# Resampling steps of eight channels, with paired row products and column products in three half-height passes

### What is the reference?

```python
x = conv3x3(x, w, pad=2) + b_conv + bias           # 128 x 66 x 66
x = _sep_pass(x, up_filter, axis=2, up=2, pad=(9, 8), gain=2.0)    # rows up, 12 taps
x = _sep_pass(x, up_filter, axis=3, up=2, pad=(9, 8), gain=2.0)    # columns up
x = jnp.where(x >= 0, x, 0.2 * x) * sqrt(2)
x = _sep_pass(x, down_filter, axis=2, down=2)      # rows down
x = _sep_pass(x, down_filter, axis=3, down=2)      # columns down, 128 x 64 x 64
```

### What was edited?

A step is now eight channels, and there are 16 steps. A row product takes two channels as its stationary side (128 columns), so its output fills 128 partitions and one bank of 504 columns holds eight channels. The high and the low part of that output go to two buffers, `SH` and `SL`, each 128 partitions high, the channels of a pair in the two partition halves. The column products become three passes, upH x SH, upH x SL and upLL x SH, each over 64 rows and for both halves; half a writes bank 2 + a, which no longer alternates by step. The filter's low part is needed in both halves (`upLL`). The leaky ReLU stays two evictions of 504 columns per eight channels; the copy into `Z` takes 512 columns at once. The edge pieces and VectorE's tap sums are laid two to a step.

```diff
@@ -36,9 +36,9 @@
 NR2 = HC // CROWS
 CONV_ORDER = [0, 1, NR2 - 1, NR2 - 2, *range(2, NR2 - 2)]
 TG3 = CROWS // 2
-FIRST_AT, ROWS_AT, COLUMNS_AT = 4, 6, 13
-GC = 4
-NG4 = C // GC
+FIRST_AT, ROWS_AT, COLUMNS_AT = 4, 6, 12
+GC, PC = 8, 4
+NG8 = C // GC
 HEADS, HD = 8, 16
 EPS_BN = 1e-5
 GAIN = float(np.sqrt(2.0))
@@ -112,7 +112,7 @@
             ("gram", CB), ("gdiag", CB), ("den", 4), ("rden", 4), ("dmat", CB), ("alog", CB), ("amax", 4), ("aexp", CB), ("asum", 4))]
         w3H, w3L = sb("w3H", [C, TAPS, C], f32r), sb("w3L", [C, TAPS, C], f32r)
         b3, upm = sb("b3", [C, 3]), sb("upm", [128, UM])
-        upH, upL = sb("upH", [128, UM], f32r), sb("upL", [128, UM], f32r)
+        upH, upL, upLL = sb("upH", [128, UM], f32r), sb("upL", [128, UM], f32r), sb("upLL", [128, UM], f32r)
         upf, dnf = sb("upf", [C, 12]), sb("dnf", [C, 12])
         dnw = sb("dnw", [UM, H])
         wkvc, wkm = sb("wkvc", [C, 2 * C]), sb("wkm", [C, 2 * HEADS])
@@ -176,8 +176,9 @@
         Cn, at = place("Cn", at, [C, EK, EK])
         Yn, at = place("Yn", at, [C, EK, EK])
         En, at = place("En", at, [C, EK, EY])
-        SA, at = place("SA", at, [128, 2, GC * UM], f32r)
-        Yt, at = place("Yt", at, [128, 2, GC * UM])
+        SH, at = place("SH", at, [128, 2, PC * UM], f32r)
+        SL, at = place("SL", at, [128, 2, PC * UM], f32r)
+        Yt, at = place("Yt", at, [128, 2, 2, PC * UM])
         Z, at = place("Z", at, [UM, H, C])
 
         sq3, at = place("sq3", 0, [128, 2, BW])
@@ -635,46 +636,52 @@
                     if G == 0:
                         pe.wait_ge(xt_dve, 2 * NR2)
                     pe.wait_ge(s1_done, max(G - 1, 0))
-                    for c in range(GC):
-                        ps = bank[s][0:H, c * UM:(c + 1) * UM]
-                        pe.matmul(ps, XhS[:, GC * G + c, :], upH[:, :], start=True, stop=False)
-                        last = pe.matmul(ps, XhS[:, GC * G + c, :], upL[:, :], start=False, stop=True)
+                    for k in range(PC):
+                        ps, pair = bank[s][:, k * UM:(k + 1) * UM], XhS[:, GC * G + 2 * k:GC * G + 2 * k + 2, :]
+                        pe.matmul(ps, pair, upH[:, :], start=True, stop=False)
+                        last = pe.matmul(ps, pair, upL[:, :], start=False, stop=True)
                     last.then_inc(s1_ready, 1)
 
                 def up_columns(G, s):
                     pe.wait_ge(s1_done, G + 1)
-                    pe.wait_ge(y_done, max(G - 1, 0))
-                    ps = bank[2 + s][0:UM, 0:GC * UM]
-                    pe.matmul(ps, upH[:, :], SA[:, s, :], start=True, stop=False)
-                    pe.matmul(ps, upL[:, :], SA[:, s, :], start=False, stop=True).then_inc(s2_ready, 1)
+                    pe.wait_ge(y_done, 2 * G)
+                    for n, (up, part) in enumerate(((upH, SH), (upH, SL), (upLL, SH))):
+                        for a in range(2):
+                            half = slice(a * H, (a + 1) * H)
+                            last = pe.matmul(bank[2 + a][0:UM, 0:PC * UM], up[half, :], part[half, s, :], start=n == 0, stop=n == 2)
+                            if n == 2:
+                                last.then_inc(s2_ready, 1)
 
                 def down_columns(G, s):
-                    pe.wait_ge(y_done, G + 1)
                     pe.wait_ge(z_done, max(G - 1, 0))
-                    for c in range(GC):
-                        last = pe.matmul(bank[4 + s][0:UM, c * H:(c + 1) * H], Yt[0:UM, s, c * UM:(c + 1) * UM], dnw[:, :], start=True, stop=True)
+                    for a in range(2):
+                        pe.wait_ge(y_done, 2 * G + a + 1)
+                        for k in range(PC):
+                            c = 2 * k + a
+                            last = pe.matmul(bank[4 + s][0:UM, c * H:(c + 1) * H], Yt[0:UM, s, a, k * UM:(k + 1) * UM], dnw[:, :], start=True, stop=True)
                     last.then_inc(s3_ready, 1)
 
                 up_rows(0, 0)
                 up_rows(1, 1)
                 edge(0, 8)
                 up_columns(0, 0)
-                for G in range(NG4 - 2):
+                for G in range(NG8 - 2):
                     s = G % 2
                     up_rows(G + 2, s)
+                    edge(1, edge_step(2 * G - COLUMNS_AT))
                     up_columns(G + 1, 1 - s)
                     down_columns(G, s)
-                    edge(1, edge_step(G - COLUMNS_AT))
-                up_columns(NG4 - 1, 1)
-                down_columns(NG4 - 2, 0)
-                down_columns(NG4 - 1, 1)
+                    edge(1, edge_step(2 * G + 1 - COLUMNS_AT))
+                up_columns(NG8 - 1, 1)
+                down_columns(NG8 - 2, 0)
+                down_columns(NG8 - 1, 1)
 
 
             def down_rows(p, half):
                 if half == 0:
                     if p == 0:
                         keep_warm(bank[2], 4)
-                        pe.wait_ge(z_done, NG4)
+                        pe.wait_ge(z_done, NG8)
                     if p >= 2:
                         pe.wait_ge(s4_dve, p - 1)
                         if p % 2 == 0:
@@ -988,24 +995,26 @@
 
                 def saved(G, s):
                     act.wait_ge(s1_ready, G + 1)
-                    act.wait_ge(s2_ready, max(G - 1, 0))
-                    act.activation(SA[0:H, s, :], bank[s][0:H, 0:GC * UM], ACT.Copy).then_inc(s1h_done, 1)
+                    act.wait_ge(s2_ready, max(2 * G - 2, 0))
+                    act.activation(SH[:, s, :], bank[s][:, 0:PC * UM], ACT.Copy).then_inc(s1h_done, 1)
 
                 def leaky(G, s):
-                    act.wait_ge(s2_ready, G + 1)
                     act.wait_ge(s3_ready, max(G - 1, 0))
-                    act.activation(Yt[0:UM, s, :], bank[2 + s][0:UM, 0:GC * UM], ACT.Prelu, scale=GAIN, alpha=0.2).then_inc(y_done, 1)
+                    for a in range(2):
+                        act.wait_ge(s2_ready, 2 * G + a + 1)
+                        act.activation(Yt[0:UM, s, a, :], bank[2 + a][0:UM, 0:PC * UM], ACT.Prelu, scale=GAIN, alpha=0.2).then_inc(y_done, 1)
 
                 saved(0, 0)
                 saved(1, 1)
                 edge(0, 8)
                 leaky(0, 0)
-                for G in range(NG4 - 2):
+                for G in range(NG8 - 2):
                     s = G % 2
                     saved(G + 2, s)
+                    edge(1, edge_step(2 * G - COLUMNS_AT))
                     leaky(G + 1, 1 - s)
-                    edge(1, edge_step(G - COLUMNS_AT))
-                leaky(NG4 - 1, 1)
+                    edge(1, edge_step(2 * G + 1 - COLUMNS_AT))
+                leaky(NG8 - 1, 1)
 
             def layer3():
                 def deviations(q):
@@ -1306,28 +1315,33 @@
 
                 def keep(G, s):
                     v.wait_ge(s3_ready, G + 1)
-                    v.tensor_copy(Z[:, :, GC * G:GC * G + GC], bank[4 + s][0:UM, 0:GC * H].rearrange("p (c y) -> p y c", c=GC)).then_inc(z_done, 1)
+                    v.tensor_copy(Z[:, :, GC * G:GC * (G + 1)], bank[4 + s][0:UM, :].rearrange("p (c y) -> p y c", c=GC)).then_inc(z_done, 1)
 
                 def rest(G, s):
                     v.wait_ge(s1h_done, G + 1)
-                    v.tensor_tensor(SA[H:2 * H, s, :], bank[s][0:H, 0:GC * UM], SA[0:H, s, :].bitcast(f32), ALU.subtract).then_inc(s1_done, 1)
+                    v.tensor_tensor(SL[:, s, :], bank[s][:, 0:PC * UM], SH[:, s, :].bitcast(f32), ALU.subtract).then_inc(s1_done, 1)
+
+                def filtered(g):
+                    columns_in(g)
+                    if g < FIR + 8:
+                        rows_out(g - FIR)
+                    elif g < FIR + 10:
+                        for n in range(2):
+                            rows_out(2 * g - FIR - 20 + n)
+                    columns_out(2 * (g - FIR - 9))
 
                 rest(0, 0)
                 rest(1, 1)
-                for G in range(NG4 - 2):
+                for G in range(NG8 - 2):
                     s = G % 2
                     rest(G + 2, s)
+                    edge(1, edge_step(2 * G - COLUMNS_AT))
+                    filtered(2 * G)
                     keep(G, s)
-                    edge(1, edge_step(G - COLUMNS_AT))
-                    columns_in(G)
-                    if G <= FIR + 9:
-                        rows_out(G - FIR)
-                    if G == FIR + 10:
-                        rows_out(FIR - 2)
-                        rows_out(FIR - 1)
-                    columns_out(2 * (G - FIR - 11))
-                keep(NG4 - 2, 0)
-                keep(NG4 - 1, 1)
+                    edge(1, edge_step(2 * G + 1 - COLUMNS_AT))
+                    filtered(2 * G + 1)
+                keep(NG8 - 2, 0)
+                keep(NG8 - 1, 1)
 
             def layer3():
                 def resampled(p):
@@ -1409,6 +1423,7 @@
                     v.tensor_tensor(cgb[:, :], cgp[:, 2:3], cgd[:, 2:3], ALU.add)
                     v.tensor_tensor(b3[:, 2:3], b3[:, 0:1], b3[:, 1:2], ALU.add)
```

(1 more changed line is left out.)

### What does the profiler show before the change?

The page is one execution under the profiler, slowest core; times in us unless marked ns, Lnnn a source line. Parts: engine busy times, 40 slices in busy tenths (PEclk is TensorE's granted clock), DMA queues, the critical chain, the costliest instruction groups (busy, mean ns, idle before and its releaser), DMA issues.

```text
span 644.1 us, 11219 instructions; the slowest of 8 cores (640.1 to 644.1 us)
## 1 busy us (share of the span) xinstructions
PE 610.7 (95%) x4353; PEld 399.6 (62%) x4353; DVE 407.0 (63%) x657; ACT 326.3 (51%) x614; POOL 254.7 (40%) x206
## 2 busy tenths in 40 slices
PE   6988999999999999999999988878999999999997
PEld 3445555555555555555455366646999899998852
DVE  2766777777777777777342532558284498676753
ACT  3553555464645556464653336575444556543334
POOL 2235767677776767777785700015000000000000
PEclk9988999999999999999999986999999999999999
DMA  8100000000000000000000000000000000000003
GB/s 220 42 1 1 1 2 1 2 1 1 1 2 2 1 1 2 1 1 1 2 1 0 2 1 2 2 2 0 1 2 1 1 2 1 2 2 1 2 0 132
DMA packets 6429, 7.02 MB, mean 11 GB/s; under 512 B 2534, under 2 KB 4072, under 8 KB 6376
## 3 DMA queue, kind: packets, MB, share of 16 engines
q1 hardware_dynamic: 6376, 6.30, 3.4%
HBM read 4.20 MB, written 2.10 MB: 10 GB/s over the span
## 4 chain that ended last, share of the span: by engine, by line
PE 85%; DVE 8%; ACT 4%; issue 2%; DMA 1%; POOL 0%; SPq 0%; ACTq 0%
PE banks L409 19%; PE banks L378 14%; PE banks L582 7%; PE banks L358 6%; PE banks L456 5%; PE banks L383 5%; PE banks L655 3%; DVE mx L1075 2%; PE banks L327 1%; PE banks L683 1%; PE banks L390 1%; PE banks L648 1%; PE banks L294 1%; PE banks L333 1%; PE banks L479 1%
## 5 line engine op out<-in xcount | busy, mean ns | idle before, releaser
L1461 POOL TENSOR_TENSOR evens<-evens,E 128x512 f32<-128x512 f32 x144 | 184.2, 1279 | 62.5 <-ACT E L860 49.9
L1075 DVE TENSOR_REDUCE mx<-banks 128x2 f32<-128x1024 f32 x128 | 156.8, 1225 | 64.5 <-PE banks L359 64.5
L860 ACT ACTIVATE E<-banks 128x512 f32<-128x512 f32 x256 | 132.5, 604 | 106.8 <-PE banks L383 105.9
L409 PE MATMUL banks<-E,g 128*64 128x512 f32 x512 | 123.8, 605 | 0.0
L409 PEld LDWEIGHTS banks<-E,g 128*64 128x64 f32 x512 | 31.1, 136 | 59.4 <-issue 51.0
L358 PE MATMUL banks<-PhH,ThH 64*128 64x512 f32 x128 | 58.8, 460 | 5.3 <-DVE mx L1075 5.3
L1108 DVE TENSOR_TENSOR banks<-E,banks 128x512 f32<-128x512 f32 x80 | 54.9, 686 | 13.0 <-ACT E L860 12.9
L359 PE MATMUL banks<-PhH,ThH 64*128 64x512 f32 x128 | 59.1, 462 | 0.0
L358 PEld LDWEIGHTS banks<-PhH,ThH 64*128 64x128 f32 x128 | 23.8, 186 | 52.9 <-DVE mx L1075 40.9
L378 PE MATMUL banks<-ThH,PhH 64*128 64x512 f32 x256 | 52.5, 404 | 0.0
L378 PE MATMUL banks<-ThL,PhH 64*128 64x512 f32 x256 | 51.6, 397 | 0.0
(11 more groups left out here) (242 smaller groups left out, 1077.4 us busy)
## 6 DMA issues: line engine op xcount, KB each, us to landing
X_sb<-x SPq DMA_DIRECT2D x8, 256.0 KB, 6.6
out<-oo SPq DMA_DIRECT2D x8, 256.0 KB, 2.1
w<-w SPq DMA_DIRECT2D x1, 576.0 KB, 7.6
w_sb<-w SPq DMA_DIRECT2D x1, 288.0 KB, 6.4
wkvc_sb<-wkv SPq DMA_DIRECT2D x1, 128.0 KB
wlast_sb<-wlast SPq DMA_DIRECT2D x1, 65.0 KB
wth_sb<-wth SPq DMA_DIRECT2D x1, 64.0 KB, 2.2
wph_sb<-wph SPq DMA_DIRECT2D x1, 64.0 KB, 3.0
```

The lines of the kernel that those rows point to most:

```text
L409: last = pe.matmul(psYH[h * CB:(h + 1) * CB, :], g32[:, i + h, :], E32[:, (T + h) % NE, :], start=i == 0, stop=i == MC - 2)
L860: act.activation(E32[:, T % NE, :], psS[T % NS], ACT.Exp).then_inc(exp_done, 1)
L1075: v.reduce_max(mx8[:, j % 2, t:t + 2, k], psA[:, :].rearrange("p (t m) -> p t m", t=2), AX.X).then_inc(a_used, 1)
L1461: pool.tensor_tensor(evens[:, :], evens[:, :], E32[:, T % NE, :], ALU.add).then_inc(pool_sum, 1)
```

### What were the times without the change?

| | before |
|---|---|
| median of 3 runs | 645.85 us |
| profiled execution: time, span of its slowest core | 645.9 us, 644.1 us |
| span of the eight cores | 640.1 to 644.1 us |
| TensorE busy | 610.7 us (95%) |
| VectorE busy | 407.0 us (63%) |
| ScalarE busy | 326.3 us (51%) |
| L1313, VectorE subtraction of a step, mean, in the stage | 676 ns, x32, 21.5 us |
| L1309, VectorE copy into Z of a step, mean | 425 ns, x32, 13.6 us |
| L992 and L997, ScalarE evictions of a step, mean | 583 and 592 ns |

### What was predicted before the run?

TensorE was taken to bound the resampling stage: steps save 6.1 us, loosened VectorE adds part of 2 us, banks and Z copy give back about 1. Likeliest 7 us less, about 638.8 us, range 635.2 to 642.2.

### Did it help?

The kernel needs nearly the same time, 0.28% less.

The changed kernel takes 644.47 us (median of 10 runs) beside 646.26 us (median of 10) of the kernel before. The ratio is 0.9972, 95% interval 0.9963 to 0.9981: 1.8 us less, where 7 had been forecast.

What follows compares the result with a forecast made beforehand.

Steps and rivals of the forecast that it cites:

- That TensorE bounds the stage: Resampling stage: TensorE is the limit, busy 67.05 of 67.40 us at full clock, with VectorE busy 53.37.
- Row products halved in number: Row products per eight channels: eight instead of sixteen, each load-limited at about 0.11 us, 0.87 us instead of 1.04.
- The surprise that they might still cost 0.06 us each: Row products stay at 0.06 us each despite the wide load, giving about 632 us; no separate chance stated.
- Six column products over half the rows: Column products per eight channels: opposite row halves run together, 0.23 us a pair, 0.70 to 0.75 us instead of 1.02.
- the down products stay at 1.6: Down products per eight channels: unchanged by the new layout, at 1.6 us.
- the forecast's way to a slower kernel, no overlap: Column products in 64-row halves do not overlap: six passes take 1.3 us, about 648 us; no separate chance stated.
- The sum: TensorE's step of eight channels: 3.25 to 3.3 us instead of 3.66, saving some 6.1 us over 16 steps.
- A loss of about 1 us by the single column banks and the longer last copy into `Z`: Resampling stage: single column banks and a longer last Z copy give back about 1 us of the saving.
- VectorE sets the pace late in the stage of before, and the change loosens it: Late resampling stage: VectorE's 0.68 us subtraction serves eight channels, halving about 21.5 us; worth part of 2 us.

### Why the change gave a quarter of what was forecast

The main cause: the column products over 64 rows stand between products over 128 or 126 rows, and each of the 16 visits to the other height costs TensorE 0.34 us, 5.5 us in the stage. With three full-height products in place of the three pairs (part of the computation left out, the same column time) the stage, from the first row product to the first product of the next stage, took 61.4 us instead of 66.9, against 68.2 before. That is 6.8 us less than before, close to the 7 us forecast. With the same products and waits as in the changed kernel, but one more visit in each of 15 steps, the stage took 72.2 us, 0.35 us more for each.

Point by point:

| us per eight channels | predicted | three full-height products | changed kernel |
|---|---|---|---|
| row products | 0.87 | 0.92 | 1.02 |
| column products | 0.70 to 0.75 | 0.74 | 0.88 |
| down products | 1.6 | 1.67 | 1.79 |
| step | 3.25 to 3.3 | 3.33 | 3.69 |

- That TensorE bounds the stage: right. It is busy 65.5 of 66.1 us.
- Row products halved in number, each limited by its load of 128 columns at about 0.11 us: right. Their starts are 0.11 us apart; only the step from the last of them to the column products, which spans the change of height, is 0.20. The surprise that they might still cost 0.06 us each did not come.
- Six column products over half the rows, as three side-by-side pairs, in 0.70 to 0.75 us: this is the step that failed (0.88 us), and with it "the down products stay at 1.6" (1.79). The overlap is real (0.23 us for a pair in the middle), so the forecast's way to a slower kernel, no overlap, did not come either. What was left out is the price at the edges of the run. Against the run with three full-height products it shows in all three terms: 0.10 us behind the row products, 0.14 in the column products, 0.12 in the down products, whose first load stands bare. The price was computed from a pair in the middle of a run of 64-row products in the attention stage of the kernel before; in the same trace the pair at the end of such a run took 0.33 us, and the load behind it began only with its own product.
- The sum: the terms forecast (0.87, 0.70 to 0.75, 1.6) add up to 3.17 to 3.22 us, not to 3.25 to 3.3, so by its own terms the forecast saved 0.44 to 0.49 us a step, 7.0 to 7.8 us in 16 steps, instead of 6.1. The slip did not make the forecast fail; without it the forecast would have been further off. That the step with three full-height products came to 3.33 us, near the stated sum, is in part luck: its row products took 0.05 us and its down products 0.07 us more than forecast, about as much as the slip.
- A loss of about 1 us by the single column banks and the longer last copy into `Z`: too high. The changed kernel shows one wait of the column products for the leaky eviction, 0.26 us, in the second step. The last copy takes 0.69 us instead of 0.42, but TensorE runs filler products under it, and from their start to the next stage it is 1.01 us, against 1.00 before. In front of the first border piece TensorE waits another 0.34 us for VectorE's tap sums. Timeline at the first of these waits, in the changed kernel:

```profile
512.09 1.07 ACT L1005 ACTIVATE Yt<-banks 126x504 f32<-126x504 f32 x2 [0.55 <-PE banks L651]
...
513.31 0.49 PE L651 MATMUL banks<-SH,upH_sb 64*126 64x504 f32 x2 [0.26 <-ACT Yt L1005]
```

- VectorE sets the pace late in the stage of before, and the change loosens it: right, and it is the largest part of what the stage gained. In the kernel before, column products that stand 1.83 us apart in the other steps without a border piece stood 1.88, 2.21, 2.08, 1.94 and 1.89 us apart here:

```profile
562.85 0.44 PE L648 MATMUL banks<-SA,upH_sb 128*126 128x504 f32 x1
564.73 0.49 PE L648 MATMUL banks<-SA,upH_sb 128*126 128x504 f32 x1
566.94 0.49 PE L648 MATMUL banks<-SA,upH_sb 128*126 128x504 f32 x1 [0.18 <-DVE SA L1313]
569.02 0.49 PE L648 MATMUL banks<-SA,upH_sb 128*126 128x504 f32 x1
570.96 0.50 PE L648 MATMUL banks<-SA,upH_sb 128*126 128x504 f32 x1
572.85 0.44 PE L648 MATMUL banks<-SA,upH_sb 128*126 128x504 f32 x1
```

  The excess is 0.85 us, and 0.25 us more in the stretch from 520 to 527 us. VectorE was busy 9.90 of the 10.4 us from 562.0 to 572.4, and by the profile the weight loads of these column products waited four times for the subtraction in the stage, 0.9 us together. In the changed kernel the steps of this part stand 3.67 to 3.69 us apart, like all others without a border piece; its subtraction is the same 0.68 us and serves eight channels:

```profile
L1318 DVE COPY Z<-banks 126x512 f32<-126x512 f32 x16 | 11.1, 691 | 16.7 <-PE banks L661 16.7
L1322 DVE TENSOR_TENSOR SL<-banks,SH 128x504 fp32r<-128x504 f32 x16 | 10.9, 682 | 9.2 <-ACT SH L999 9.1
```

Added up from starts, the 1.3 us of the stage are: 0.5 lost in the steps (16 of 3.69 us for 32 of 1.83), 1.1 gained where VectorE had held TensorE up, 0.2 gained in the steps with border pieces, and the rest, about 0.5, at the beginning and the end of the stage.

So the two parts of the change worked against each other. With the paired row products and four full-height column products, as many as before (the result is of no use, since such a product adds up the two channels of a pair), the stage took 64.9 us, 3.3 less than before; the half-height passes that the paired layout needs gave 2.0 of these back. The kernel's time fell by 1.8 us (0.0019 to 0.0037 of it by the interval, 1.2 to 2.4 us), the stage by 1.3 us on every core. Of the other half microsecond nothing can be said; it is within the interval.

The Trainium skill, TensorEngine Tiling (Array Packing), section Key Properties, says that changing the tiling mode, as against changing only the tile, drains TensorE. The runs agree with it as far as they go: adding and taking away visits to the 64-row height moved the stage by 0.35 and 0.34 us a visit. That the machine drains is the page's account of it; the traces show only that the next load does not start ahead of its product and what a visit costs.

What stays open: the column products over 64 rows always ran in side-by-side pairs, so the runs do not separate the price of the height from one of beginning and ending the pairs. The kernel before has one product over 64 rows that stands unpaired between transposes over 128 rows; its load and the load behind it also begin only with their own products, at 417.04 and 417.30 us. That speaks for the height, but is a single place. Why the border pieces and the fill of the pipeline cost what they do in the new order was only added up from the timeline, not tested. The gain of 1.1 us from VectorE was read from the starts, and no run tested it either. Whether fewer visits of more products each, the column products of two steps in one run, would pay was not tried.

### What carries over to other kernels?

Price a group of products by how it stands among its neighbours. Products over half the rows ran side by side at 0.23 us a pair inside a run, but a visit to that height, in and out, cost 0.35 us, so a stage with three pairs a step took 2.0 us longer than one with four full-height products of 0.22 us each. Here the pairs came with the layout that halved the row products, and the two have to be priced together: a step of 3.69 us for eight channels against 3.66 before. Before changing the height of one group, compare the pairs saved with the changes added, or keep the whole run at one height; and read the price at the edge of such a run, which a trace often has somewhere already.

### What did the runs show of the hardware that was not expected?

- At a change between 64-row and full-height products no weight load ran ahead: the load began with its own product, 0.32 us after the start of the last pair, where it otherwise starts 0.23 us ahead of its product under the one before. A visit in and out cost 0.34 to 0.35 us at the full granted clock (1.00 in the stage).
- Between products over 128 and over 126 rows there was no such cost, although operands and type changed: from the fp32r column products over 128 rows to the fp32 down products over 126 rows the load ran 0.23 us ahead (524.26 to 524.49 us in the run with three full-height products).
- A product that moves 126 columns cost 0.11 us when it loaded 128 columns, and 0.06 us when it loaded 64: of the two it is the load that made the difference. The same shows in the down products, 0.10 to 0.11 us a pass for 126 loaded and 64 moved columns. The Trainium skill, TensorE: Matmul & The Clock Gate, section LDWEIGHTS (loading the stationary operand), counts a load by its columns, not its rows. The traces agree: a load of 126 columns shows 181 to 184 ns over 64 rows and 187 to 189 ns over 128 rows, and a load of 64 columns over 128 rows 137 ns.
